# Shift rows placed by DMA, attention outputs kept transposed, head roots on ScalarE

## The diff under test

- Cross-attention: VectorE transposes the 32 columns of shifts in 32-row blocks, one DMA writes the block to DRAM, and four DMAs read it into the rows of the q stack. TensorE's eight transposes and ScalarE's four copies of a group go.
- Both attentions: the products are stored transposed and undivided. The sums of exponentials are read back once per sequence, inverted by VectorE and stored; the next stage loads products and inverses (spread by a broadcast DMA) and multiplies them in one VectorE instruction. The transposes of the outputs go, in these stages and ahead of the two output projections.
- Self inputs: ScalarE squares q and k out of PSUM and takes the square roots of the head means; VectorE inverts the roots and refines them in three steps. The weights of the key norm are folded into those of the query norm.
- Rings skip a bank where a use has gone (in the scores, at two of 13 steps), so that the turns still come out even.

Its core:

```diff
+            qn, kn = c["row_c"][:, 5 * D:6 * D], c["row_c"][:, 6 * D:7 * D]
             dve.wait_ge(rows_dma, 32)
-            dve.tensor_scalar(qn, qn, DK ** -0.5, None, ALU.mult).then_inc(dve_setup, 1)
+            dve.scalar_tensor_tensor(qn, qn, DK ** -0.5, kn, ALU.mult, ALU.mult).then_inc(dve_setup, 1)
...
+        def turns(hh, j):
+            return 2 if hh == HG - 1 and j in TWO_TURNS else 1
...
+            def rows_in(n, g):
+                sp.wait_ge(neg_ready, n + 1)
+                sp.dma_start(scr["shift"][n % 2], shift_t[:]).then_inc(shift_dma, 16)
+                sp.wait_ge(shift_dma, 16 * n + 16)
+                blocks = scr["shift"][n % 2].rearrange("(k v) r -> v k r", k=4)
+                for e in range(2):
+                    for part in range(2):
+                        at, v = e * RH + SHIFT + part, (2 * e + part) * 2 * TT
+                        sp.dma_start(q_stack[g][at:at + 1, :, :].bitcast(F32).rearrange("p r n -> p (r n)"),
+                                     blocks[v:v + 2 * TT]).then_inc(rows_dma, 16)
+            load(0, 1)
...
+                        sp.wait_ge(rden_stored, 16)
+                        load_attention(sp, scr, x, 0, inputs)
+                    sp.wait_ge(pv_copied, b * NG + (g + 1))
+                    ended = b * NG + g - 1
+                    if ended < 0:
+                        sp.sem_inc(o_stored[0], 16)
                     else:
-                        sp.wait_ge(m_sems[1], b * M_U + (M_FIRST + g * G_M + 2 * NATURAL_AT + 1 + 4))
-                    sp.dma_start(scr["o"][b * NG + g], o_nat[:, g % 2]).then_inc(o_stored[g % 2], 16)
+                        sp.dma_start(scr["o"][ended // NG, ended % NG], o_t[:, g % 2]).then_inc(o_stored[g % 2], 16)
+                    if b > 0 and g == 0:
+                        sp.wait_ge(o_stored[0], 16 * (1 + b * NG // 2 + 1))
+                        sp.wait_ge(o_stored[1], 16 * (1 + b * NG // 2))
+                        if b > 1:
+                            sp.wait_ge(rden_stored, 16 * (b - 1))
+                        load_denominators(sp, scr["o"][b - 1], den, den_dma)
+                    if b > 0 and g == 2:
+                        sp.wait_ge(rden_ready, b)
+                        store_reciprocals(sp, scr["rden"][b - 1], den, rden_stored)
+                    if b * NG + g + 1 < B * NG:
+                        rows_in(b * NG + g + 1, (g + 1) % NG)
                     if b < B - 1:
                         sp.wait_ge(pv_done, b * PV_STEPS + ((g + 1) * NKT + SLOTS))
                         apart(sp, waits_apart)
                         load(b + 1, g)
...
-            def shift_rows(sr, groups, pair):
-                pe.wait_ge(neg_ready, groups + 1)
-                bank = sr.acquire()
-                for tt in range(TT):
-                    rows = neg_nat[:, tt, 2 * pair:2 * pair + 2, :].bitcast(F32).rearrange("p h c -> p (h c)")
-                    last = tr(bank[:, tt * P:(tt + 1) * P], rows, ident_f)
-                last.then_inc(s_sems[0], 1)
-            def rows_in_place(sr, n, groups):
-                pe.wait_ge(rows_ready, 2 * (groups + 1))
-                sr.wait_released(n)
-            def natural(mr, groups):
-                pe.wait_ge(pv_copied, groups + 1)
-                bank = mr.acquire()
-                for tt in range(TT):
-                    last = tr(bank[:, tt * P:(tt + 1) * P], o_t[:, tt * P:(tt + 1) * P], ident_f)
-                last.then_inc(m_sems[0], 1)
+                   skip_group_check=masked).then_inc(s_sems[0], turns(hh, j))
+                if turns(hh, j) > 1:
...
-            def rows_in(sr, g, pair):
-                bank = sr.take()
-                for e in range(2):
-                    rows = slice(e * RH + SHIFT, e * RH + SHIFT + 2)
-                    act.activation(q_stack[g][rows, pair, :], bank[rows, 0:S], ACT.Copy)\
-                        .then_inc((rows_ready, s_sems[1])[e], 1)
...
             def outputs(b, g):
-                act.wait_ge(m_sems[0], b * M_U + (M_FIRST + (g - 1) * G_M + 2 * NATURAL_AT + 1))
+                act.wait_ge(o_stored[g % 2], b * (16 * NG // 2) + 16 * (g // 2 + 1))
                 act.wait_ge(pv_done, b * PV_STEPS + (g * NKT + SLOTS))
-                act.activation(o_t[:], pv, ACT.Copy).then_inc(pv_copied, 1)
...
-            def negate(v, mr):
+            def negate(v, mr, n):
                 mr.wait_released(mr.n)
                 v(dve.tensor_reduce(neg[:], mx[:], AX.X, ALU.max, negate=True))
-                flat = neg_nat[:].rearrange("p t h c -> p (t h) c")
-                v(dve.tensor_copy(flat[:, :, SHIFT], neg[:]))
-                dve.tensor_tensor(flat[:, :, SHIFT + 1], neg[:], flat[:, :, SHIFT].bitcast(F32), ALU.subtract)\
-                    .then_inc(neg_ready, 1)
-            def natural(v, mr, slot):
-                bank = mr.take().rearrange("p (t h c) -> p t h c", t=TT, h=HG)
-                v(dve.reciprocal(rden[:], bank[:, :, :, DK]))
-                dve.tensor_tensor(o_nat[:, slot], bank[:, :, :, 0:DK],
-                                  rden[:].unsqueeze(3).to_broadcast([P, TT, HG, DK]), ALU.mult).then_inc(m_sems[1], 1)
-            mr, v = Ring(dve, m_banks, m_sems, M_U, 0), Chain(dve, dve_steps, 2, 0)
+                high, low = (shift[:, :, part, :].rearrange("p e (r t) -> p t r e", t=TT) for part in range(2))
+                by_tile = neg[:].rearrange("p (t r e) -> p t r e", t=TT, r=2)
+                v(dve.tensor_copy(high, by_tile))
+                v(dve.tensor_tensor(low, by_tile, high.bitcast(F32), ALU.subtract))
+                if n > 0:
+                    dve.wait_ge(shift_dma, 16 * n)
+                dve.transpose(shift_t[:], shift[:].bitcast(F32).rearrange("p e i n -> p (e i n)")).then_inc(neg_ready, 1)
...
+def load_outputs(sp, outputs, rden, o_raw, spread, sem):
+    for kt in range(KT):
+        groups = outputs[2 * kt:2 * kt + 2].rearrange("g (h r) n -> (g h) r n", r=2 * DK)
+        sp.dma_start(o_raw[:, kt, :], groups[:, 0:DK, :]).then_inc(sem, 16)
+        one_over = rden[kt * H // 2:(kt + 1) * H // 2].unsqueeze(1).to_broadcast([H // 2, DK, S])
+        sp.dma_start(spread[:, kt, :], one_over).then_inc(sem, 16)
+def load_denominators(sp, outputs, den, sem):
+    rows = outputs.rearrange("g (h r) (s n) -> (g h) r s n", r=2 * DK, n=P // 2)
+    sp.dma_start(den, rows[:, DK, :, :]).then_inc(sem, 16)
+def store_reciprocals(sp, rden, den, sem):
+    sp.dma_start(rden.rearrange("h (s n) -> (h s) n", n=P // 2), den).then_inc(sem, 16)
...
+            def queries_and_keys(sr, slot):
+                for tt in range(TT):
+                    bank = sr.take()
+                    act.activation(qk_slots[:, slot, tt, :], bank, ACT.Copy).then_inc(qk_copied, 1)
+                    act.activation(squares[:, tt, :], bank, ACT.Square).then_inc(s_sems[1], 1)
...
+            def head_root(b):
+                act.wait_ge(head_in, b + 1)
+                act.activation(head_rs[:], head_ms[:], ACT.Sqrt).then_inc(head_out, 1)
...
-                qk = qk_slots[:, slot]
+            def head_squares(v, uses):
                 dve.wait_ge(s_sems[1], uses + N_S)
-                for tt in range(TT):
-                    v.step(dve.tensor_tensor(squares[:, tt, :], qk[:, tt, :], qk[:, tt, :], ALU.mult))
-                v.settle()
-                flat = head_ms[:].rearrange("p t s h -> p (t s h)")
+                apart(dve, waits_apart)
+                flat = head_ms[:]
                 v(dve.tensor_reduce(flat, squares[:].rearrange("p t (h c) -> p (t h) c", c=DK), AX.X, ALU.add))
                 dve.tensor_scalar(flat, flat, 1.0 / DK, RMS_EPS, ALU.mult, ALU.add).then_inc(head_in, 1)
+            def head_roots(v, b):
+                dve.wait_ge(head_out, b + 1)
+                v(dve.reciprocal(head_rs[:], head_rs[:]))
+                v(dve.scalar_tensor_tensor(head_t[:], head_rs[:], -0.5, head_rs[:], ALU.mult, ALU.mult))
+                v(dve.tensor_tensor(head_t[:], head_t[:], head_ms[:], ALU.mult))
+                v(dve.scalar_tensor_tensor(head_rs[:], head_t[:], 1.5, head_rs[:], ALU.add, ALU.mult))
             def head_norm(v, slot, side, ready):
                 lo = D * side
+                by_head = head_rs[:].rearrange("p (t s h) -> p t s h", t=TT, s=2)
                 for tt in range(TT):
...
+                        if j == 2 and g == 1:
+                            dve.wait_ge(den_dma, 16 * b + 16)
+                            apart(dve, waits_apart)
+                            dve.reciprocal(den, den).then_inc(rden_ready, 1)
+                    dve.wait_ge(o_stored[g % 2], b * (16 * NG // 2) + 16 * (g // 2 + 1))
+                    apart(dve, waits_apart)
                     dve.wait_ge(pv_done, b * PV_STEPS + ((g + 1) * TT + 2))
-                    dve.tensor_copy(o_t[:], pv).then_inc(pv_copied, 1)
+                    dve.tensor_copy(o_t[:, g % 2], pv).then_inc(pv_copied, 1)
...
-            def attention_transposed(mr, b):
```

(90 more changed lines are left out.)

300 lines of the change are left out of this document (136 added, 164 removed).

## The computation

```python
# cross-attention, on layernorm(x) and ctx (mask is all true)
q, k, v = heads(x_ln @ W_q.T + b_q), heads(ctx @ W_k.T + b_k), heads(ctx @ W_v.T + b_v)
attn = softmax(where(mask, q @ k.T / sqrt(16), -1e9))
x = x + (attn @ v) @ W_o.T + b_o
# block on xn = layernorm(x)
h = rms(xn, n1_w)
q, k, v = rms(heads(h @ wq.T), qn_w), rms(heads(h @ wk.T), kn_w), heads(h @ wv.T)
ao = softmax(where(causal, q @ k.T / 4, -inf)) @ v
x2 = xn + (ao @ wo.T with columns 0:64 set to 0)
xf = rms(x2, n2_w)
w = the two largest of softmax(xf @ gate_w.T), divided by their sum, 0 elsewhere
moe = w0*e0(xf) + w1*e1(xf) + w2*e2(xf) + w3*e3(xf)      # gelu / silu MLPs
x = x + x2 + (moe with columns 0:64 set to 0)
```

## Where the time went without the edit

| | |
|---|---|
| time, median of 3 (lowest to highest) | 3098.1 us (3083.25 to 3098.46) |
| profiled execution: its own time, span | 3087.73 us, 3086.1 us |
| busy in the span: TensorE, VectorE, ScalarE, GpSimd | 87%, 66%, 57%, 10% |
| cross-attention, 700 to 1100 us: busy of 400 us, TensorE, VectorE, ScalarE | 382.88, 353.86, 324.45 |
| self inputs, 1700 to 2000 us: busy of 300 us, TensorE, VectorE, ScalarE, GpSimd | 193.24, 198.52, 193.79, 172.64 |
| self-attention, 2000 to 2400 us: busy of 400 us, TensorE, VectorE, ScalarE | 338.27, 300.54, 221.35 |
| experts, 2700 to 3086 us: busy of 386 us, TensorE, VectorE, ScalarE | 365.54, 137.13, 95.93 |
| granted TensorE clock, share of full speed: whole span; 700 to 1100; 1700 to 2000 | 0.94; 0.98; 0.79 |

### Profiler output for the unedited kernel

One profiled execution on the slowest core, in us unless ns is written; L12 is line 12 of the kernel. 1 busy time (PEld: TensorE's weight loads), 2 busy tenths in 40 slices (PEclk: granted clock), 3 DMA queues, 4 the chain that ended last, 5 costly groups with the idle time before them and its releaser, 6 DMA issues. The chain is left out here.

```text
span 3086.1 us, 50035 instructions
## 1 busy us (share of the span) xinstructions
PE 2688.6 (87%) x16582; PEld 1572.1 (51%) x16582; DVE 2038.5 (66%) x4877; ACT 1757.6 (57%) x3180; POOL 320.0 (10%) x144
## 2 busy tenths in 40 slices
PE   5888799999999999999956774688887899999999
PEld 4666433333333333333335553344444788888887
DVE  3455788999888889999337774778776433333332
ACT  3554178888778888888817766556554222222222
POOL 2111100000000000000027675200000000000000
PEclk9999599999999999999968887799999899999999
DMA  5878913333333333332035433333333000000000
GB/s 211 321 286 310 257 40 68 70 76 64 61 62 62 62 62 71 69 75 47 4 121 170 134 130 123 93 80 85 79 81 97 21 28 28 27 28 27 27 4 11
DMA packets 113718, 283.30 MB, mean 92 GB/s; under 512 B 43843, under 2 KB 70515, under 8 KB 109555
## 3 DMA queue, kind: packets, MB, share of 16 engines
q1 hardware_dynamic: 108531, 266.23, 31.9%
q0 software_dynamic: 5008, 14.96, 1.5%
HBM read 165.30 MB, written 113.34 MB: 90 GB/s over the span
## 5 line engine op out<-in xcount | busy, mean ns | idle before, releaser
L1042 DVE TENSOR_REDUCE cross_mx<-psum 128x1 f32<-128x512 f32 x1536 | 960.4, 684 | 93.8 <-PE psum L840 78.6
L1018 ACT ACTIVATE cross_probs<-psum 128x512 f32<-128x512 f32 (+1 forms) x1664 | 860.8, 604 | 208.0 <-PE psum L855 206.3
L855 PE MATMUL psum<-cross_q_stack,cross_k_stack 50*128 50x512 f32 (+1 forms) x1248 | 493.7, 458 | 42.7 <-ACT cross_probs L1018 38.1
L840 PE MATMUL psum<-cross_k_stack,cross_q_stack 50*128 50x512 f32 (+1 forms) x1536 | 503.9, 418 | 0.4 <-DVE cross_mx L1042 0.4
L855 PEld LDWEIGHTS psum<-cross_q_stack,cross_k_stack 50*128 50x128 f32 (+1 forms) x1248 | 205.4, 181 | 460.9 <-ACT cross_probs L1018 392.9
L2045 ACT ACTIVATE expert_h<-psum 128x512 f32<-128x512 f32 x192 | 114.9, 599 | 444.5 <-PE psum L1971 444.4
L892 PE MATMUL psum<-cross_probs,cross_v_aug 128*17 128x512 f32 (+1 forms) x2496 | 331.0, 602 | 0.4 <-ACT cross_probs L1018 0.4
L1766 DVE CUSTOM_DVE_ANT_0 self_junk<-psum,causal_q 128x128 bf16<-128x128 f32 (+3 forms) x534 | 244.9, 487 | 67.4 <-PE psum L1637 29.1
L1749 ACT ACTIVATE self_probs<-psum 128x256 f32<-128x256 f32 (+3 forms) x512 | 196.4, 440 | 124.6 <-PE psum L1713 122.3
L840 PEld LDWEIGHTS psum<-cross_k_stack,cross_q_stack 50*128 50x128 f32 x1536 | 238.1, 188 | 9.7 <-DVE cross_mx L1042 7.0
L1637 PE MATMUL psum<-self_k_stack,self_q_stack 96*128 96x128 bf16 (+3 forms) x534 | 167.0, 321 | 35.8 <-DMA self_vs<-scratch_vs 19.0
(11 more groups left out here) (203 smaller groups left out, 4286.8 us busy)
## 6 DMA issues: line engine op xcount, KB each, us to landing
cross_k_stack<-scratch_k SPq DMA_DIRECT2D x144, 200.2 KB, 7.3
scratch_k<-prep_k_part SPq DMA_DIRECT2D x32, 801.0 KB, 9.3
scratch_q<-prep_q_stack SPq DMA_DIRECT2D x8, 2048.0 KB, 13.3
prep_mask_b<-mask POOLq DMA_DIRECT2D x9, 1601.0 KB, 7.2
scratch_v<-prep_v_aug SPq DMA_DIRECT2D x8, 1768.0 KB, 7.2
self_k_stack<-scratch_ks SPq DMA_DIRECT2D x36, 384.0 KB, 4.2
self_q_stack<-scratch_qs SPq DMA_DIRECT2D x36, 384.0 KB, 4.8
prep_ctx_sb<-ctx_t SPq DMA_DIRECT2D x8, 1601.0 KB, 16.3
```

The lines of the kernel that those rows point to most:

```text
L840: last = mm(out, q_stack[g][half(e), r, t * P:(t + 1) * P], k_stack[g][half(e), r, lo:lo + w], start=not masked, stop=True, skip_group_che ...
L855: mm(bank[0:r, :], k_stack[g][half(hh), hh // 2, j * P:j * P + r], q_stack[g][half(hh), hh // 2, :], start=not masked, stop=True, skip_gro ...
L1018: act.activation(probs[0:r, step % SLOTS, hh, :], bank[0:r, :], ACT.Exp).then_inc(s_sems[1], 1)
L1042: dve.tensor_reduce(mx[:, tt * HG + 2 * pair + e, c:c + 1], bank[:, 0:WIDE], AX.X, ALU.max)\
```

## Measured

New time over old: 0.9755, so faster.

The kernel with the change takes 3020.61 us (median of 4 runs, 3017.91 to 3023.52), before it 3096.16 us beside it: a ratio of 0.9755 with a 95% interval of 0.9727 to 0.9784, 75.5 us off. It was forecast faster, at 2970 us with a range of 2920 to 3035: the time is inside the range, the gain is six tenths of the 128 us of the sum. The profiled execution after took 3019.63 us, its span is 3017.9 us.

The account below looks back on a forecast made before the run. In cross-attention TensorE was taken to set the pace, VectorE close behind. Gains of 51 (cross-attention), 40 (self inputs), 29 (self-attention) and 8 us (experts), 128 us off 3098, gave 2970 us, range 2920 to 3035.

Parts of the forecast that it names:

- the 128 us of the sum: Whole kernel: cross-attention 51, self inputs 40, self-attention 29 and experts 8 us, together 128 us off 3098.
- the two largest terms: Forecast gains of 51 us in cross-attention and 40 us in self inputs.
- forecast 0.9 us a group and 29 us: Self-attention: 32 groups each lose four transposes, 0.67 us, and some waiting of TensorE; 0.9 us each, 29 us in all.
- forecast 1.6 of the 1.97 us a group and 51 us: Cross-attention: transposes taken out free 1.97 us of TensorE per group; 1.6 us gained over 32 groups, 51 us.
- since VectorE then sits almost level with TensorE: Cross-attention: the reason given for expecting 1.6 us a group, not the full 1.97 us taken off TensorE.
- forecast 5 us a sequence and 40 us: Self inputs: roots and squares on ScalarE close the 39.2 us loop some 5 us sooner, eight times, 40 us.
- the squares hold VectorE for 5.87 us before the next root can start: Self inputs: VectorE's squares were taken to delay the next root by 5.87 us, so moving them shortens the loop.
- the next limit: Self inputs: ScalarE, busy about 65% there, was to limit the loop after the roots and squares moved to it.
- forecast 8 us: Experts: eight transposes per batch leave a busy TensorE, about 1 us each batch, 8 us in all.
- The way to a slower kernel: Cross-attention: late shift rows through DRAM stop TensorE 6 us per group boundary, 190 us, kernel near 3160 us; slower 0.05.

## Review

### Why the prediction came out as it did

The direction was right, and the time of 3020.6 us lies inside the forecast range of 2920 to 3035 us, but in part by luck: of the sum's 128 us the two largest terms (cross-attention and self inputs, 91 us) gave 7.4, and a stall that the prediction did not know of went away with the change and gave more than 20 back. Put back by padding alone, that stall took the kernel to 3040.5 us, outside the range.

**Main cause of the outcome.** The kernel is 75.5 us faster mainly through self-attention, which is 49.6 us shorter between its first and last output copies. Two things are in that. The groups lost the transposes and the division of their outputs (12.14 to 11.33 us from one output copy to the next inside a sequence; 31 steps of 0.81 give 25 us). And VectorE's loop over sequences, which begins earlier in its program now, no longer stands still at its back edge, where its last instruction jumps to its first: the steps from one sequence to the next fell from 16.0 to 11.7 us (seven of them, 30 us, of which 7 x 0.81 is work). Two runs put these back one at a time. With the transposes and the division of the outputs back, self-attention took 25.1 us more (378.8 in place of 353.7). With the loop padded back to its old place by instructions that only count a semaphore, it took 22.0 us more: the steps between sequences took 14.8 us, the queue of instruction loads moved 40 packets in this stage in place of 4 (38 before the change), and the kernel took 3040.5 us. So about 20 of the 75.5 us hang on the place of the loop, and by the packets they are the loading of its code. Its length alone is not the cause: with the transposes and the division back the loop was 344 instructions long, against 341 before and 332 after, began where the changed kernel's begins, and did not stall. The Trainium skill, "Advanced Engine Details and Errata", section ISA Cache, says that the store of VectorE's instructions has two lines of 256 instructions each. By that a loop of this length fits or does not by where it begins, which agrees with a stall that goes by place. Which bound the old place crosses is not shown: counted from VectorE's first instruction the loop began at 2429 before and begins at 2403 now, and both would lie in the same two lines.

**Self-attention, forecast 0.9 us a group and 29 us.** The groups gave 0.81, 25 us in all, and the stage 49.6. The prediction put the groups' gain down to four transposes of 0.67 us on TensorE and some waiting around them; with the transposes put back alone groups took 11.77 us, with VectorE's reciprocal and multiplication too 12.06 to 12.18, so VectorE's instructions carried nearly half. The idle time without a releaser between sequences was in the trace of before (27.0 us over the stage in VectorE's list of waits, 18.9 of it in seven stalls of 2.5 to 2.9 us at the back edge), and was not read.

**Cross-attention, forecast 1.6 of the 1.97 us a group and 51 us.** The prediction expected 1.6 us "since VectorE then sits almost level with TensorE". The step that failed is that it had no term for the banks that the change skips to keep the turns even. By the waits the limit is the ring of three score banks between TensorE and ScalarE: a plain step takes 2.6 us before and after, and work on TensorE counted only at the steps where it stood. There it did count: with the skipped banks taken out of three groups in four, those groups took 34.4 us, 1.77 us less than the 36.17 of before, so the size of 1.6 was within reach, and VectorE did not stand in the way. But the change itself skips a bank at two steps of each group, 0.49 us each, and groups took 35.37: 0.80 us gained. With those skips out the kernel took 2996.6 us, 24 us less.

A second loss of 14 us came at the end of the stage, and the prediction had no term for it either. TensorE's clock held at 2.4 GHz through the last group before and fell to 1.2 GHz after, and the group took 46.7 us in place of 32.7. There are no maxima left to compute there, and the change had taken transposes out: in the 7 us ahead of the fall TensorE was busy for 5.36. With matmuls of no use in that stretch the clock held, the last group took 33.7 us and the kernel 3004.6 us. That more work holds the clock is shown; that the transposes taken out were what tipped it was not tried apart. The Trainium skill, "TensorE: Matmul & The Clock Gate", Part 1 on the clock gate, gives 1.2 and 2.4 GHz as the clock's two levels, and the trace agrees with them: 1.00 and 0.51 in the granted clock.

**Self inputs, forecast 5 us a sequence and 40 us.** The loop over sequences went from 40.0 to 41.1 us. The step that failed is the move of the squares: "the squares hold VectorE for 5.87 us before the next root can start", so taking them off VectorE was to shorten the loop. With the squares back on VectorE and the roots left on ScalarE the loop took 38.7 us in place of 41.1, and the kernel 3008.3 us: VectorE had that time free beside ScalarE's casts. ScalarE, named in the prediction only as the next limit, was on the loop at once, and the squares lengthened it. So the squares' move cost 2.4 us a sequence, and the rest of the change in this stage gave 1.3 of the 5. GpSimd's 10.55 us roots did block the small root, and that part came (VectorE's wait for it fell from 3.63 to 1.12 us). By the timeline new work on VectorE took most of it back: 1.21 us for the outputs' product, 0.95 + 3 x 0.29 = 1.82 us for the inverse roots.

**Experts, forecast 8 us.** 5.4 us, two thirds of the forecast; no run tried whether the eight transposes of a sequence were what gave it.

**The way to a slower kernel.** The prediction feared 190 us if queued loads made the two hops of the shift rows through DRAM late at each group. They were not late in the steady state: the first hop landed after 1.4 us (median of 32), with seven steps of 2.6 us to spare. Only behind the large weight copy of the first group did it take 11.7 us; that once TensorE waited 2.1 us for the rows, and the group took 39.7 us in place of 37.6.

### What to carry to other kernels

Where two engines wait for each other across a ring of buffers (here the score banks between TensorE and ScalarE), price the ring's turn, not the engines' sums: work taken off either side counts only at steps where it lengthened the turn, and a buffer skipped to keep the count even is a cost like any other. Before moving work to an engine with a low busy share, look at whether that engine is on the stage's loop; the free engine may be the one that the work is leaving. Read idle time without a releaser at a loop's head as possible loading of code, and at the tail of a stage look at the granted clock of a TensorE that has just been given less to do.

### What the runs showed of the hardware

- VectorE stood 2.57 us (before) and 2.87 us (padded) at the back edge of a loop of 341 instructions, with 101 packets on the instruction queue; a loop of 332 instructions beginning 26 earlier had no such stall and 67 packets, and one of 344 with that earlier beginning had none either and 66 packets.
- TensorE's clock fell to its lower level after a stretch in which it was busy for 5.36 of 7 us, and then stayed there while it was busy for 31.10 of 34 us; with filling, at 13.27 of 15 and 17.14 of 20 us, it stayed up.
- VectorE transposed 128x32 fp32 in blocks in 213 ns, and a ScalarE square root of 128x128 took 328 ns, against 10.55 us for half as many roots on GpSimd.
